# Four chained attention layers: slot 0's squared norms from a Gram matrix, and another order of SP's first transfers

## What was changed

In slot 0 the text's place in the ring is taken by the Gram matrix of batch 0's words, upper triangle of 128-blocks, with the block off the diagonal doubled. A new hop G computes it in the filling, ACT copies it, POOL copies it to the other three places of the ring. The text product of the second chunk then has 141 columns. Its result y is multiplied with the exponentials in row form and summed by DVE (y.p is the squared norm), and ACT copies the 13 other columns. The row form is kept in three buffers, not two; the third lies in the weights of layer 3, whose load waits. Slot 0's copy of the image columns goes from DVE to ACT. For batches 1 to 3 of layer 0, the maxima of the four image columns are no longer made in each unit, but once a group from the copied columns. Batch 0's text is not loaded. SP sends batch 1's keys, then batch 2's context and x, batch 1's queries, batch 1's text and batch 2's keys, and only then the other loads. The order of banks of the hops is turned round, since there is one hop more.

```diff
-    return [5] if 0 <= s < B else [6, 5, 3, 2] if s == SLOTS else [5, 6] if s < 0 else [6, 5]
+    return [5] if 0 <= s < B else [5, 6, 2, 3] if s == SLOTS else [5, 6]
...
-            sp.wait_ge(text_zeroed, 1)
-            load_text(0)
             load(identb[:], "identb", loaded_late)
             load(spatial[:], "spatial", loaded_late)
             first_to_stack()
-            for b in range(2, B):
+            keys_to_stack(1)
+            load_ctx(sp, 2)
+            load_x(sp, 2)
+            queries_to_stack(1)
+            load_text(1)
+            keys_to_stack(2)
+            for b in range(3, B):
                 load_ctx(sp, b)
                 load_x(sp, b)
             load(bo[:], "bo", loaded_late)
             load(ipmask[:], "ipmask", loaded_late)
             load(wvip[:], "wvip", loaded_w[0])
             load(wo[:], "wo", loaded_wo)
-            keys_to_stack(1)
-            queries_to_stack(1)
+            queries_to_stack(2)
             sp.dma_start(wq[:, 1:NL], t["wq"][:, 1:NL]).then_inc(loaded_wq[1], 16)
             load_later(0)
-            load_text(1)
-            keys_to_stack(2)
-            queries_to_stack(2)
...
                     for c in range(KT):
-                        ins = mm(out[:, 0:E + COLS], probs[:, n % 8, c, qt * P:(qt + 1) * P],
-                                 text[:, batch(s) % 2, n % RING, c, 0:E + COLS], start=(c == 0), stop=(c == KT - 1))
+                        first = 0 if s else c * P
+                        ins = mm(out[:, first:E + COLS], probs[:, n % 8, c, qt * P:(qt + 1) * P],
+                                 text[:, batch(s) % 2, n % RING, c, first:E + COLS], start=(c == 0), stop=(c == KT - 1))
...
+                elif kind == "G":
+                    out = begin(key)
+                    for c in range(KT):
+                        for e in range(2):
+                            ins = mm(out[:, c * T + c * P:(c + 1) * T], ctxT[:, e, b * T + c * P:b * T + (c + 1) * P],
+                                     ctxT[:, e, b * T + c * P:(b + 1) * T], start=(e == 0), stop=(e == 1))
...
                 act.wait_ge(rowmax_ready, row_units(j, u))
-                if j >= 2:
-
-                    act.wait_ge(st_full, st_count(0, 4 * (j - 2) + 3))
+                copy(s_ip[:, 0, qt].rearrange("p (s e) n -> p s e n", e=2)[:, 2 * j:2 * j + 2, half, :],
+                     source[:].rearrange("p (s t) -> p s t", s=2)[:, :, T - NIP0:T])
+                if j >= 3:
+
+                    act.wait_ge(y_copied, (4 * (j - 3) + half + 3) * QT)
...
+                    if s == 0:
+                        copy(taken_out[:, qt, h], bank[TEXT_BANKS[m % len(TEXT_BANKS)]][:, E:E + COLS]).then_inc(y_squared, 1)
+                        continue
                     nc.scalar.activation(y, y, ACT.Square, accum_out=norm2[:, s % 2, qt, h:h + 1]).then_inc(y_squared, 1)
...
-                runs = {0: [(0, 1), (1, 2)], 1: [(0, 1)], 2: [(0, 1), (1, 2)], 3: [(0, 1), (1, 3), (3, 4)]}[l]
+                runs = {0: [(0, 1)], 1: [(0, 1)], 2: [(0, 1), (1, 2)], 3: [(0, 1), (1, 3), (3, 4)]}[l]
...
+                    if s == 0:
+                        words = SEGS[0][0][1]
+                        y = bank[TEXT_BANKS[m % len(TEXT_BANKS)]][:, 0:words]
+                        nc.vector.tensor_tensor_reduce(out=y, in0=y, in1=rows[h // 4 % 3][:, qt, h % 4, 0:words],
+                                                       scale=1.0, scalar=0.0, op0=ALU.mult, op1=ALU.add,
+                                                       accum_out=norm2[:, 0, qt, h:h + 1]).then_inc(y_copied, 1)
+                        continue
...
+                    if layer(a) == 0:
+                        heads = slice(2 * j0, 2 * j1)
+                        for qt in range(QT):
+                            image = s_ip[:, batch(a), qt].rearrange("p (s e) n -> p e s n", e=2)[:, :, heads]
+                            most = negmax[:, a % 2, qt, H:2 * H].rearrange("p (e s) -> p e s", e=2)[:, :, heads]
+                            ins = nc.vector.tensor_reduce(most, image, AX.X, ALU.max, negate=True)
+                        link(ins)
...
+                        taken(pool, ("G", 0))
+                        for c in range(KT):
+                            words = P - NIP0 * c
+                            first = text[0:words, 0, 0, c, c * P:E].unsqueeze(1).broadcast_to([words, RING - 1, E - c * P])
+                            ins = nc.gpsimd.tensor_copy(text[0:words, 0, 1:RING, c, c * P:E], first)
+                        ins.then_inc(gram_copied, 1)
```

More of the change, by code:

```diff
@@ L210 @@
 PLACES = {
-    "filling": dict(K=[1], Q=[2], NORM=[0], V=[7]),
+    "filling": dict(K=[1], Q=[2], NORM=[0], G=[6], V=[7]),
     "first": dict(K=[1, 6, 14], Q=[3, 9, 18], V=[12], M=[17]),
@@ L280, in hops @@
         keys["NORM"] = [("NORM", 0)]
+        keys["G"] = [("G", 0)]
         keys["V"] = [("V", 0, 0)]
@@ L442, in program @@
         bo = sb("bo", [HALF, NL, 2])
-        wk = [sb(f"wk{l}", [P, len(SEGS[l]), 2, C]) for l in range(NL)]
-        wv = [None] + [sb(f"wv{l}", [P, len(SEGS[l]), 2, C]) for l in range(1, NL)]
+        wk = [sb(f"wk{l}", [P, len(SEGS[l]), 2, C]) for l in range(NL - 1)]
+        wv = [None] + [sb(f"wv{l}", [P, len(SEGS[l]), 2, C]) for l in range(1, NL - 1)]
+        last_weights = sb("last_weights", [P, 2, len(SEGS[-1]) * 2 * C])
+        for weights, i in ((wk, 0), (wv, 1)):
+            weights.append(last_weights[:, i].rearrange("p (g e c) -> p g e c", g=len(SEGS[-1]), e=2))
         wvip = sb("wvip", [P, 2, C])
@@ L502, in program @@
         shared = sb("shared", [P, 16 * T])
-        rows = shared[:].rearrange("p (j q h t) -> p j q h t", j=2, q=QT, h=4)
+        quad_rows = QT * 4 * T
+        rows = [x.rearrange("p (q h t) -> p q h t", q=QT, h=4)
+                for x in (shared[:, 0:quad_rows], shared[:, quad_rows:2 * quad_rows],
+                          last_weights[:].rearrange("p i x -> p (i x)")[:, 0:quad_rows])]
         steered = shared[:, 0:4 * T].rearrange("p (i x) -> p i x", i=2)
@@ L553, in program @@
         rows_ready = sem("rows_ready")
+        gram_copied = sem("gram_copied")
         hop_taken = {i: sem(f"hop{i}_taken") for i in (5, 6, 2, 3)}
@@ L667, in load_text @@
             def load_text(b):
+                if b == 1:
+                    sp.wait_ge(text_zeroed, 1)
                 for c, rows in enumerate((P, P - NIP0)):
@@ L673, in load_later @@
             def load_later(s):
+                if s == NL - 2:
+                    sp.wait_ge(y_copied, H * QT)
                 if 0 <= s < NL - 1:
@@ L856, in rows_turned @@
                             ins = nc.tensor.transpose(out[:, c * S + qt * P:c * S + (qt + 1) * P],
-                                                      rows[:, h // 4 % 2, qt, h % 4 + i, c * P:(c + 1) * P], ident[:])
+                                                      rows[h // 4 % 3][:, qt, h % 4 + i, c * P:(c + 1) * P], ident[:])
                     ins.then_inc(st_full, 1)
@@ L942, in text_product @@
                 if h == 0:
-                    pe.wait_ge(loaded_text[batch(s) % 2], 32 * (batch(s) // 2 + 1))
+                    if s:
+                        pe.wait_ge(loaded_text[s % 2], 32 * (s // 2 + s % 2))
+                    else:
+                        taken(pe, ("G", 0))
+                if (s, h) == (0, 1):
+                    pe.wait_ge(gram_copied, 1)
                 if n == 0:
@@ L1222, in exponentials_by_row @@
                     h = half + 2 * i
-                    ins = nc.scalar.activation(rows[:, j % 2, qt, h, 0:text_keys], source[:, i * T:i * T + text_keys],
+                    ins = nc.scalar.activation(rows[j % 3][:, qt, h, 0:text_keys], source[:, i * T:i * T + text_keys],
                                                ACT.Exp, bias=row_bias(qt, 4 * j + h), scale=SCALE)
@@ L1305, in hop @@
                         .then_inc(hop_taken[hb], 1)
+                elif kind == "G":
+                    act.wait_ge(hop_full, n + 1)
+                    act.wait_ge(text_zeroed, 1)
+                    for c in range(KT):
+                        for k in range(c, KT):
+                            words = P - NIP0 * c
+                            ins = copy(text[0:words, 0, 0, c, k * P:(k + 1) * P],
+                                       src[0:words, c * T + k * P:c * T + (k + 1) * P], 2.0 if k > c else None)
+                    ins.then_inc(hop_taken[hb], 1)
                 elif kind == "AT":
@@ L1359, in hop @@
                     act.wait_ge(hop_full, n + 1)
+                    if b == 0:
+                        act.wait_ge(y_copied, H * QT)
                     if b >= 2:
@@ L1460, in row_maxima @@
                 raw = negmax[:, 0, qt, h0:h0 + 3:2]
[L1461 to L1464, removed]
+                nc.vector.tensor_reduce(raw, src[:, :, 0:SEGS[0][0][1]], AX.X, ALU.max, negate=True).then_inc(s_free, 1)
+                dve.wait_ge(s_free, n + 1)
```

(7 more changed lines are left out.)

## The program it belongs to

```python
text_ehs, ip_ehs = ehs[:, :-4], ehs[:, -4:]                 # 252 words, 4 image tokens
probs_t  = softmax(q @ k_t.T * scale)                       # per head, 256 x 252
text_out = probs_t @ v_t
qsem = probs_t @ text_ehs                                   # 256 x 256 for each head
qsem = qsem / max(|qsem|, 1e-12)                            # the norm is all that is needed of its length
sem  = qsem @ l2norm(ip_ehs).T
probs_ip = softmax(q @ k_ip.T * scale + 0.5 * sem) * spatial_mask
out  = (text_out + probs_ip @ v_ip) @ W_out + b_out + x
```

## Baseline

| | |
|---|---|
| profiled execution | 623.39 us, its span 621.6 us |
| median of three runs | 626.79 us |
| PE busy | 553.0 us (89%) |
| DVE, ACT, POOL busy | 391.8, 397.2, 152.9 us |
| chain that ended last, by engine | PE 61%, DVE 21%, ACT 10%, issue 5% |
| chain, by line | text product L958 21%, maxima L1491 8% |
| DVE multiply-or-add with reduce, 128 x 179 from a bank (L1506) | 362 ns each |
| PE transposes L856 in the chain from 30.44 us | eight in 0.87 us |
| busy of 10 us from 30.00: PE, ACT, DVE | 10.00, 7.32, 3.46 us |
| busy of 10 us from 60.00: PE, ACT, DVE | 10.00, 7.08, 4.11 us |
| busy of 10 us from 100.00: PE, ACT, DVE | 9.36, 6.59, 8.40 us |
| PE clock granted, 40 to 50 us | 0.88 |

### One profiled run, no edit

How to read it: one execution, slowest core, us unless ns; L and a number is a source line. 1 busy time by engine, 2 the same in 40 slices (tenths; PEclk the granted TensorE clock), 3 DMA queues, 4 the chain that set the end, 5 groups by cost and what they waited for, 6 DMA issues and landing times.

```text
span 621.6 us, 12418 instructions
## 1 busy us (share of the span) xinstructions
PE 553.0 (89%) x4140; PEld 364.8 (59%) x4140; DVE 391.8 (63%) x1585; ACT 397.2 (64%) x1003; POOL 152.9 (25%) x257
## 2 busy tenths in 40 slices
PE   8899989999999999997778868879898899888886
PEld 4667656676777777773444535446555565554544
DVE  4534557665455455437766998987767868778123
ACT  3875646655676568557755778876657766656762
POOL 5213012000200020014344576651311211112111
PEclk9998999999999999996886999899989999999999
DMA  7866244500450040005022141432432524210100
GB/s 201 189 157 176 61 87 102 129 4 21 141 128 8 17 111 7 8 17 116 8 67 62 35 102 56 88 98 67 111 78 71 131 51 111 69 28 12 27 2 21
DMA packets 61260, 46.31 MB, mean 74 GB/s; under 512 B 4482, under 2 KB 59722, under 8 KB 61198
## 3 DMA queue, kind: packets, MB, share of 16 engines
q1 hardware_dynamic: 60334, 44.81, 29.8%
q10 hardware_dynamic: 864, 0.71, 0.5%
HBM read 27.95 MB, written 17.55 MB: 73 GB/s over the span
## 4 chain that ended last, share of the span: by engine, by line
PE 61%; DVE 21%; ACT 10%; issue 5%; POOL 2%; DMA 1%; SPq 0%; DVEq 0%; ACTq 0%
PE bank L958 21%; DVE negmax L1491 8%; PE bank L966 8%; PE bank L871 5%; PE bank L927 5%; PE bank L987 4%; PE bank L1022 4%; ACT probs L1210 4%; PE bank L839 4%; DVE bank L1518 3%; DVE bank L1506 2%; PE bank L934 2%; DVE rest L1632 2%; PE bank L856 1%; PE bank L1058 1%
## 5 line engine op out<-in xcount | busy, mean ns | idle before, releaser
L1491 DVE TENSOR_REDUCE negmax<-bank 128x2 f32<-128x154 f32 (+3 forms) x600 | 187.5, 366 | 19.3 <-PE bank L839 18.7
L1210 ACT ACTIVATE probs<-bank 128x512 f32<-128x512 f32 x260 | 142.9, 595 | 46.8 <-PE bank L871 28.0
L958 PE MATMUL bank<-early_late,probs 128*128 128x269 f32 x640 | 167.7, 405 | 1.9 <-DVE parts_out L1529 1.7
L958 PEld LDWEIGHTS bank<-early_late,probs 128*128 128x128 f32 x640 | 115.9, 191 | 37.5 <-issue 11.0
L1257 ACT ACTIVATE bank<-bank 128x256 f32<-128x256 f32 x160 | 59.6, 373 | 60.9 <-PE bank L958 60.0
L871 PE MATMUL bank<-qstack,kstack 54*128 54x256 bf16 (+1 forms) x600 | 60.8, 280 | 34.2 <-ACT probs L1210 12.9
L871 PEld LDWEIGHTS bank<-qstack,kstack 54*128 54x128 bf16 (+1 forms) x600 | 18.9, 94 | 82.8 <-ACT probs L1210 46.1
L839 PE MATMUL bank<-kstack,qstack 48*128 48x256 bf16 x624 | 64.9, 278 | 2.0 <-issue 1.5
L1835 POOL TENSOR_TENSOR shared<-shared 128x512 f32<-128x512 f32 x40 | 51.4, 1287 | 54.6 <-ACT shared L1186 54.6
L1813 POOL TENSOR_TENSOR early_late<-vals_wide,colscale 128x26 f32<-128x26 f32 x80 | 17.2, 237 | 188.4 <-PE bank L958 184.7
L1529 DVE COPY parts_out<-bank 128x13 f32<-128x13 f32 x160 | 24.4, 167 | 55.1 <-ACT bank L1257 54.3
(11 more groups left out here) (132 smaller groups left out, 762.9 us busy)
## 6 DMA issues: line engine op xcount, KB each, us to landing
kstack<-k_dram SPq DMA_DIRECT2D x32, 240.0 KB
qstack<-q_dram SPq DMA_DIRECT2D x32, 240.0 KB, 4.4
k_dram<-ksplit SPq DMA_DIRECT2D x16, 240.0 KB, 3.8
q_dram<-qsplit SPq DMA_DIRECT2D x16, 240.0 KB, 2.3
k_dram<-ksplit SPq DMA_DIRECT2D x16, 160.0 KB, 2.7
q_dram<-qsplit SPq DMA_DIRECT2D x16, 160.0 KB, 2.0
early_late<-in_text SPq DMA_DIRECT2D x4, 512.0 KB
early_late<-in_text SPq DMA_DIRECT2D x4, 496.0 KB
```

The costliest lines, as they stand in the source:

```text
L958: ins = mm(out[:, 0:E + COLS], probs[:, n % 8, c, qt * P:(qt + 1) * P], text[:, batch(s) % 2, n % RING, c, 0:E + COLS], start=(c == 0), st ...
L1210: nc.scalar.activation(dst, source, ACT.Exp, scale=SCALE).then_inc(probs_ready, 1)
L1491: return nc.vector.tensor_reduce(dst[:, :, g:z], src[:, :, lo:hi].rearrange("p s (g k) -> p s g k", g=z - g), AX.X, ALU.max, negate=True)
```

## Forecast, written ahead of the run

TensorE was taken to bind slot 0 from 28 to 98 us. Gains of 10 us (text products), 3 us (stall) and 1 us (reductions) sum to 14, less 4 us allowance, giving 617 us, range 611 to 622.5.

## Timing with the edit

Slower: a run takes 0.69% more time than it did.

The changed kernel takes 628.31 us (median of 20 runs) against 623.38 us for the kernel before (20 runs too), a ratio of 1.0069 with a 95% interval of 1.0049 to 1.0088. It is slower by about 4.9 us. The median of 626.79 us from which the prediction started came from the first three runs of the kernel before.

What follows compares the result with a forecast made beforehand.

Steps and rivals of the forecast that it cites:

- the allowance for it: Batch 2's K, near 33 us: context sent near 32 us, so PE may wait once; 4 us off, bank exchanges included.
- VectorE had room in slot 0: Slot 0: VectorE, busy 4 to 6 us of each 10, can take a 440 ns multiply and sum replacing a 165 ns copy.
- The prediction's case for a slower kernel: VectorE's longer pass and late context 2 stall PE every quad, dropping its clock: 0.8 us a head, 632 us; chance 0.04.
- TensorE's saving: Slot 0's text products: four of eight instructions shorten to 120 to 130 ns, saving 0.5 us a head, 10 us for 20.
- The Gram product's 1.5 us: Gram hop adds about 1.5 us of PE in the filling, where PE waits for splits and row maxima anyway.
- The stall at the first late scores: Near 45 us: query stack sent some 5 us sooner removes the 1.5 us wait and slow text product, gaining 3 us.
- VectorE's fewer reductions: 60 reductions of 156 ns go; a few lie near 100 us, where VectorE sets the pace: 1 us gained.

## Review

### Why the prediction was wrong

The prediction was 617 us, a gain of 10 us; the changed kernel takes 628.31 us against 623.38, a loss of 4.9. The 617 us also stood on a base that was 3.4 us too high, the median of three runs, 626.79 us. In what follows, a distance at the output of slot 2 (VectorE first adds it to x, near 260 us) is taken from one profiled run of each kernel and counted from the first product of K. That product starts between 6.01 and 7.28 us, and kernels whose instructions are the same up to there differ in it too.

**The main cause is the place of one transfer.** With batch 2's context and x sent ahead of batch 1's keys, and nothing else altered, the changed kernel takes 620.27 us instead of 628.31, ratio to the kernel before 0.9967 (0.9934 to 1.0). With the new order of SP's transfers alone and no Gram matrix, the kernel before takes 629.89 us instead of 623.50. In the order of the change the context leaves at 31.22 us behind a wait for batch 1's keys and lands at 36.26 us; TensorE idles 3.28 us at the product that needs it, and the next text product takes 2.97 us instead of 1.58. Up to the output of slot 2 this costs 5.0 us.

The Trainium skill, page "DMA: Bandwidth & Descriptors", section "Anatomy of one DMA — SWDGE (gpsimd) path", states that the DMA engines do not wait on semaphores and that any such wait is made by the issuing sequencer before dispatch. By that rule everything behind a wait in SP's program is late with it, and the trace agrees: the store of batch 1's keys lands at 29.94 us, the key stack that waited for it is issued at 29.96 us, and the context's issue stands right behind, at 31.22 us.

**The step that failed** is the allowance for it. The prediction saw that the context would leave near 32 us and be wanted near 33, and took off 4 us for that and for all bank exchanges together, as "PE may wait once". PE did wait once, but the late context alone cost 8.0 us, VectorE's pass 6.7 us, and both together 10.8 us (617.54 us with the context first and the pass cut to 13 columns). A transfer wanted 1 us after it is issued had to stall. The trace of the kernel before shows how long such loads take, median 6.3 us from issue to landing:

```profile
ctxT<-in_ctxT SPq DMA_DIRECT2D x3, 256.0 KB, 6.3
```

Here it needed 5.0 us. The fall of the clock behind the stall had been priced in the same text for the other stall (3.68 us for a text product that takes 2.01) and was left out here.

**That VectorE had room in slot 0 was wrong as well.** Its multiply and sum was sized well, 438 ns against 440 estimated, and VectorE was busy only 3.5 to 6.6 us of each 10 us between 30 and 100 us before the change. But room on the average is not room at the moment: in slot 0 the second half of a text product with late scores beside it waits six times, 2.0 us in all, for a bank that VectorE reads only after 0.76 us of copying and maxima. One such head takes 2.53 us from late scores to the end of its text product, 2.50 before the change. With the pass cut to 13 columns, which leaves the other words out of the norm, the kernel takes 621.61 us, 6.7 less. Up to slot 2's output that gives 2.8 us with the context late and 4.85 us with the context early.

The prediction's case for a slower kernel joined these two causes, a stall in every group of four heads and a fallen clock, for 632 us, with a chance of 0.04. The two causes are the right ones. But the long stall comes once, and behind it the granted clock is 1.00 from 50 to 100 us, so the waits for VectorE did not lower it.

**TensorE's saving was nearly right as work and half as large as time.** A text product takes 1.58 us without a wait instead of 2.01, 0.43 us where 0.5 was forecast, 8.6 us for 20 heads where 10 was forecast: an instruction of 141 columns takes about 145 ns (an estimate from 1.58 us less four of 251 ns), not 120 to 130. The Gram product's 1.5 us did stay in the filling, as forecast: from the first product of K to the first text product it is 21.40 us instead of 21.25. With the full columns put back the kernel takes 632.60 us, only 4.3 more (5.5 us up to slot 2). Part of the rest went into the waits for VectorE, part into the wait for the context, which the longer products shorten from 3.3 to 2.3 us, and part into waits for ScalarE's exponentials by row, 1.5 us instead of 0.3 before the change.

**The stall at the first late scores went as forecast.** With the new order but the context first, and no Gram matrix, the kernel takes 620.66 us, ratio 0.9955 (0.9923 to 0.9987), and is 3.2 us ahead at slot 2; 3 us had been forecast. The query stack leaves 3 us sooner where 5 were forecast, which was enough. With the same order, the kernel with the Gram part takes 620.27 us, ratio 0.9967: that half of the change bought nothing that these runs can tell from zero, and 0.75 us in the traces up to slot 2. Up to slot 2 the terms are then 3.2 and 0.75 us gained and 5.0 us lost, and the changed kernel is 1.1 us late there. Of the 1 us forecast for VectorE's fewer reductions the traces show 0.3 us between the outputs of slots 0 and 1 (57.10 us instead of 57.40); the part near 100 us is not separated by any run.

**A term was missing.** In the profiled runs a further 2.4 us are lost at the change from layer 0 to layer 1, where all engines have the same instructions, and VectorE and ScalarE the same busy time, while TensorE's granted clock is 0.80 instead of 0.83 in one stretch and 0.74 instead of 0.79 in the next. In the changed kernel TensorE there stands still for 3.49 us and soon after for 1.09 us, waiting for VectorE, and from 290 to 300 us the granted clock is 0.50, the lower of its two levels (1.2 GHz). The Trainium skill, page "TensorE: Matmul & The Clock Gate", section "What's actually happening", states that the array's clock passes a gate set by how busy TensorE has recently been. The trace agrees: the low level stands behind those idle stretches, as it stands behind the 3.28 us stall. What no run shows is why the same work sometimes keeps the clock longer and sometimes not.

### What to carry to other kernels

When the order of transfers is changed, write down for each one moved back when it now leaves and when its first reader wants it; less time between the two than such a transfer takes to land is a stall, and the price is the stall and the slower work behind it. When work moves to an engine that is half idle, look at what stands ahead of it in that engine's order while another engine waits for a buffer: its busy share says nothing about that. A change with two parts should be timed in its parts: here one half of the new order was worth 3 us and the other half cost 8. And before two traces are compared at a late point, compare them at a point ahead of the change: here they were up to 1.3 us apart there, more than some of the terms.

### What was not expected of the hardware

The change of layer costs a different amount from trace to trace with the same instructions. The profiled runs that reached slot 2's output 4.55 and 3.01 us earlier than the kernel before lost nothing there; those 2.22 us earlier and 1.15, 3.80 and 5.46 us later lost 1.2, 2.4, 2.9 and 2.5 us, and that 8.65 us earlier lost 5.6 us. What goes with it is the granted clock. Each kernel has one trace, so it is not shown how much of this belongs to the kernel and how much to the run. Runs of one kernel differ in the same way: with the context first and the narrow pass, four runs took 614.60, 614.63, 620.46 and 622.30 us at mean granted clocks of 0.963, 0.967, 0.952 and 0.942. That the cost depends on when the work arrives there is therefore only a guess; it was not tried by itself, for instance by shifting one kernel with an idle stretch of set length ahead of slot 2. It means that more than half of a gain made in the first 100 us of this kernel can be gone by 340 us, or a small loss tripled, in the run that happens to be looked at.
